# Slot tables, warm-up count and wkv transposes of a one-core cross-attention and quantised FFN kernel

## The chip, the cores and the metric

The kernel runs on one core of a Trainium2 chip. Its time is the device time of one launch in microseconds, the median of several runs. The profile is of one execution and shows five engines: TensorE (PE, with its weight loads as PEld), VectorE (DVE), ScalarE (ACT), GpSimd (POOL) and SyncE (SP), which issues most DMAs.

## What is computed

A layer norm and cross-attention with 16 heads of 16 dimensions, then a layer norm and a gated FFN with ternary weights and quantised activations. x is (16, 56, 256), the context (16, 1500, 64), of which the causal mask leaves the first 56 rows. All is float32 at the interface.

```python
def xattn(q, latent_kv, Wq, Wkv_expand, Wout):          # q = layernorm(x)
    qp = q @ Wq.T
    k, v = jnp.split(latent_kv @ Wkv_expand.T, 2, axis=-1)
    scores = jnp.einsum('bhqd,bhkd->bhqk', qh, kh) * inv_sqrt_d   # heads split off
    scores = jnp.where(causal, scores, jnp.finfo(scores.dtype).min)
    attn = jax.nn.softmax(scores, axis=-1)
    return (attn @ vh, heads joined) @ Wout.T
def quant_weight(w):
    scale = jnp.mean(jnp.abs(w)) + EPS
    return jnp.clip(jnp.round(w / scale), -1.0, 1.0), scale
def quant_act(x):
    s = jnp.max(jnp.abs(x), axis=-1, keepdims=True) / 127.0 + EPS
    return jnp.clip(jnp.round(x / s), -128.0, 127.0), s
x = x + xattn(layernorm(x), ctx, Wq, Wkv, Wout)
x = x + qlinear(silu(qlinear(y, w_gate)) * qlinear(y, w_up), w_down)   # y = layernorm(x)
```

## The kernel before

The 896 tokens are 7 tiles of 128 rows; the 16 batches are 8 pairs. Work is cut into slots, numbered -1 to 17. Each engine has one program, a loop over the slots, in which each helper does its part for the tile or pair whose turn it is. Engines run in order; semaphores between them carry the data dependences. So the tables at the top of the file (which odd job stands in which slot, and who reads it) set the order on every engine, and a job that waits holds up all that stands behind it on its engine.

Slots 0 to 7 are the attention stage. On TensorE a slot holds, in this order: the scores of pair s (`scores`), the transpose of the attention output of pair s-2 (`aT`), the transposes of the shifted scores of pair s-1 (`tr`), the odd jobs of the slot (`MISC_JOBS` and what is appended to it), the output projection `op` where `OP_SLOTS` has one, and the products of pair s-1 with v (`pv`). VectorE takes maxima and subtracts, divides by the sums (`divide_by_sums`), and does the statistics. ScalarE does the exponentials, which read the transposes out of PSUM, and copies most other banks to SBUF. GpSimd normalises, widens keys over heads and rounds.

The odd jobs are: `wkvT`, `wqT`, `woT` (weight transposes), `ctxT` (context), `xT` t (a normalised tile), `q` p0 p1 (queries of pairs p0 to p1), `k`, `v`, `mean` w (the mean magnitude of weight w, from `asum`), `xqT` (quantised tokens). Every such product is written to one of four PSUM banks in turn (`bank0` to `bank3`), by its number in the order. Product n waits until product n-4 has been read. `VECTOR_READS` lists the jobs that VectorE reads; ScalarE reads the others, after the exponentials of the slot. `SUB_BEHIND` says how many of VectorE's reads of a slot stand ahead of the subtraction.

`LN1_SLOTS` says where tiles are normalised the first time, `ABS_SLOTS` where and on which engine the magnitudes of a weight are summed, `MEAN_SLOTS` where its mean is taken. `invert_weight_scale` on VectorE closes the slot of a mean and waits for ScalarE's copy of it. `ROUND_SLOTS` and `SIGN_SLOTS` place the rounding (GpSimd) and the sign (ScalarE) of the weights, `WIDENINGS` the key widenings on GpSimd.

Slots 8 to 17 are the gated stage: gate and up products into `sc`, silu on ScalarE, the gating product and the token maximum on VectorE, rounding on GpSimd, transposes, down product. `FINISHER` says who adds the residual.

Ahead of slot 0 TensorE multiplies zeros (`warm_up`), `WARM_PRODUCTS` times and more behind the jobs in `WARM_MORE`. `SYNC_LOADS` and `ACT_LOADS` are the two DMA queues; `hold` makes SyncE wait for wkv before it issues the second x load.

Of the kernel before, what the change touches and what calls it, by code (L numbers as in the profile page):

```python
# [9 lines left out]
P = 128  # L10
# [27 lines left out]
MISC_JOBS = {-1: [('wkvT', 0), ('wkvT', 1), ('ctxT', 0), ('xT', 0), ('wqT', 0), ('k', 0, (0, 1), (0, 1)), ('ctxT', 1), ('q', 0, 1),
      ('k', 1, (0, 4), (1,))],
 0: [('k', 0, (1, 4), (0,)), ('xT', 1), ('k', 0, (1, 4), (1,)), ('q', 1, 2), ('k', 1, (0, 4), (0,)), ('v', 0), ('v', 2),  # L40
     ('xT', 3), ('xT', 2)],
 1: [('q', 2, 4), ('xT', 5)],
 2: [('v', 1), ('v', 3)],
 3: [('xT', 4), ('woT', 0), ('xT', 6), ('q', 4, 6)],
 4: [],
 5: [('q', 6, 8)]}
# [13 lines left out]


FINISHER = ['gpsimd', 'gpsimd', 'gpsimd', 'gpsimd', 'vector', 'vector', 'vector']

def xattn_ffn(nc, x, ctx_512, wq, wkv, wout, w_gate, w_up, w_down, out):
    B, S, C = x.shape
# [11 lines left out]
    Q = 64  # L88
# [56 lines left out]
    with ExitStack() as ctx:  # L145
# [10 lines left out]
        wkv_sb = sb("wkv_sb", [P, 4, L])  # L156
# [22 lines left out]
        ident = sb("ident", [P, P])  # L179
        ident_h = sb("ident_h", [P, P], F16)  # L180
# [41 lines left out]
        wkv_in, wq_in, wo_in = sem("wkv_in"), sem("wq_in"), sem("wo_in")  # L222
# [59 lines left out]
        def const(eng, name):  # L282
            eng.wait_ge(const_ready, CONSTS.index(name) + 1)
# [27 lines left out]

        def load(eng, name):
            kind, i = (name[:-1], int(name[-1])) if name[-1].isdigit() else (name, 0)
            if kind == "hold":
                eng.wait_ge(wkv_in, 16)
                return
            if kind == "x":
                a, b = X_PARTS[i]
                eng.dma_start(x_sb[:, a:b, :], x_v[:, a:b, :]).then_inc(x_in[i], 16)
            elif kind == "ctx":  # L320
                eng.dma_start(ctx_sb[S // 2 * i:S // 2 * i + S // 2, :, :],
                              ctx_512[i::4, 0:S, :].rearrange("b (k e) l -> k b (e l)", e=2)).then_inc(ctx_in, 16)
            elif kind == "wkv":
                eng.dma_start(wkv_sb[:, :, :], wkv.rearrange("(p o) c -> p o c", o=4)).then_inc(wkv_in, 16)
            elif kind == "wq":
                eng.dma_start(wq_sb[:, :, :], wq.rearrange("(o p) c -> p o c", p=P)).then_inc(wq_in, 16)
            elif kind == "wo":
                eng.dma_start(wo_sb[:, :, :], wout.rearrange("(o p) c -> p o c", p=P)).then_inc(wo_in, 16)
            else:
                w = (w_gate, w_up, w_down)[i]  # L330
                eng.dma_start(wf_sb[:, i, :].rearrange("p (a c) -> p a c", c=w.shape[1]),
                              w.rearrange("(a p) c -> p a c", p=P)).then_inc(wf_in[i], 16)

        def read_misc(eng, copy, job):
            n = misc_no[job]
            kind, i = job[0], job[1]
            bank = MI[n % NB]
            eng.wait_ge(misc_written, n + 1)
            if kind == "wkvT":
                last = copy(wkvT[:, C * i:C * i + C], bank[:, 0:C])  # L340
            elif kind == "ctxT":
                last = copy(ctxT[:, KT // 2 * i:KT // 2 * i + KT // 2].rearrange("l (k e) -> l e k", e=2),
                            bank[:, 0:KT // 2].rearrange("l (e k) -> l e k", e=2))
# [22 lines left out]
            elif kind == "xT":  # L366
                last = copy(xnT[:, :, P * i:P * i + P], bank[:, 0:C].rearrange("p (i o) -> p i o", i=HALVES))
# [47 lines left out]
        def _(pool):  # L415
            def done(ins):
                ins.then_inc(const_ready, 1)

            def diagonal(ap, base, cols):
                return nc.gpsimd.affine_select(out=ap, in_=ap, compare_op=ALU.not_equal, fill=1.0, base=base,  # L420
                                               pattern=[[-1, cols]], channel_multiplier=1)
# [474 lines left out]
        def _(pe):  # L896
            def mm(*a, **k):
                return nc.tensor.matmul(*a, **k)  # L898
# [25 lines left out]
            def write_misc(job):  # L924
# [247 lines left out]
```

## Time and profile before

| | us |
|---|---|
| median of 3 runs | 91.38 |
| lowest, highest | 91.22, 92.11 |
| profiled execution | 91.38 |
| its span in the profile | 89.6 |
| TensorE busy | 79.8 |
| VectorE busy | 71.2 |
| ScalarE busy | 54.2 |
| GpSimd busy | 50.5 |

The span runs from the first to the last instruction that the profiler saw; 1.8 us of the execution lie around it. Busy times are sums over the span, so they don't say which engine sets the pace in which stage. The granted clock of TensorE is 1.00 in each slice of the page.

### The profile page before, as it was taken

The numbers are of one execution on the slowest core, as the hardware profiler recorded it, in microseconds if no ns is written. First come the engines' busy times: TensorE is split into PE (matmuls) and PEld (weight loads), VectorE is DVE, ScalarE is ACT, GpSimd is POOL, SyncE is SP. The second block draws the span as 40 slices with busy tenths as digits, with TensorE's granted clock in tenths as the row PEclk, the third lists the DMA queues.
The fourth block names the chain that finished last, engine by engine and source line by source line (L and its number), as shares of the span: only waits on it lengthen the run. The fifth ranks groups of instructions, "written<-read, shape, count | busy, mean of one in ns | idle before, by whom it ended". The sixth has DMA issues, their size and how long they took to land.

```text
span 89.6 us, 2477 instructions
## 1 busy us (share of the span) xinstructions
PE 79.8 (89%) x908; PEld 56.7 (63%) x908; DVE 71.2 (79%) x176; ACT 54.2 (60%) x96; POOL 50.5 (56%) x106
## 2 busy tenths in 40 slices
PE   4999999999999999999999994999764979998580
PEld 1367655788787887879778774745232646765360
DVE  4738988894695898989489994668999999999650
ACT  0610345699179859825969642978382869886400
POOL 5630378639708974669479626080648646559610
PEclk9999999999999999999999999999999999999999
DMA  1788999810000000028009090000000000101133
GB/s 27 215 269 258 320 377 368 334 48 0 7 0 11 4 0 0 0 58 187 0 13 228 19 215 0 7 0 0 0 0 0 0 0 4 59 11 55 59 117 117
DMA packets 11747, 7.59 MB, mean 85 GB/s; under 512 B 6552, under 2 KB 11480, under 8 KB 11736
## 3 DMA queue, kind: packets, MB, share of 16 engines
q1 hardware_dynamic: 11068, 6.93, 26.1%
q10 hardware_dynamic: 668, 0.51, 1.9%
q8 instruction: 7, 0.11, 0.6%
q14 instruction: 4, 0.03, 0.1%
HBM read 4.95 MB, written 0.92 MB: 65 GB/s over the span
## 4 chain that ended last, share of the span: by engine, by line
PE 69%; DVE 16%; ACT 6%; issue 3%; POOL 2%; POOLq 1%; DVEq 0%; ACTq 0%
PE bank L898 35%; PE sc L898 20%; PE bank L1029 7%; DVE h_sb L810 5%; DVE amax L817 4%; PE bank L1053 3%; ACT tern L596 2%; PE bank L1110 2%; ACT v_wide L569 1%; DVE shifted L724 1%; POOLq L145 1%; PE bank L965 1%; ACT pT L384 1%; PE bank L957 1%; ACT wf_sb L616 1%
## 5 line engine op out<-in xcount | busy, mean ns | idle before, releaser
L898 PE MATMUL sc<-wT,xqT 128*128 128x512 bf16 x56 | 13.9, 380 | 3.0 <-DVE h_sb L810 3.0
L307 POOL TENSOR_SCALAR wf_sb<-h_sb,r_tok 128x512 f32<-128x512 f32 x13 | 9.1, 715 | 10.0 <-DVE r_tok L831 10.0
L616 ACT ACTIVATE wf_sb<-sc,s_out 128x512 f32<-128x512 f32 x14 | 9.7, 689 | 5.5 <-PE sc L898 2.7
L810 DVE SCALAR_TENSOR_TENSOR h_sb<-sc,s_out,wf_sb 128x512 f32<-128x512 f32 x14 | 9.9, 740 | 1.1 <-ACT wf_sb L616 1.1
L457 POOL TENSOR_SCALAR veps<-mv 128x1 f32<-128x1 f32 x13 | 2.5, 190 | 14.3 <-DVE mv L678 9.4
L898 PEld LDWEIGHTS sc<-wT,xqT 128*128 128x128 bf16 x56 | 4.9, 98 | 8.9 <-DVE h_sb L810 5.0
L715 DVE TENSOR_REDUCE mx<-sc 128x16 f32<-128x896 f32 x8 | 8.7, 1088 | 2.1 <-PE sc L898 2.0
L898 PEld LDWEIGHTS bank<-v_wide,pT 128*64 128x64 f32 x256 | 8.1, 138 | 2.4 <-issue 2.2
L898 PE MATMUL bank<-v_wide,pT 128*64 128x34 f32 x256 | 9.0, 225 | 0.1
L817 DVE TENSOR_REDUCE amax<-h_sb 128x1 f32<-128x1024 f32 x7 | 8.5, 1220 | 0.2
L724 DVE TENSOR_TENSOR shifted<-sc,mx 128x896 f32<-128x896 f32 x8 | 8.7, 1083 | 0.1
L1029 PE MATMUL bank<-ident,shifted 128*128 128x128 f32 x64 | 8.3, 273 | 0.0
L569 ACT ACTIVATE hT<-bank 128x1024 bf16<-128x1024 f16 (+1 forms) x7 | 6.7, 962 | 2.5 <-PE bank L1110 1.8
L384 ACT ACTIVATE pT<-bank 128x448 f32<-128x448 f32 x16 | 7.9, 545 | 0.6
L569 ACT ACTIVATE attnT<-bank 128x224 f32<-128x224 f32 x8 | 2.9, 358 | 8.1 <-PE bank L1053 8.0
L898 PE MATMUL bank<-woT,attnT 128*128 128x256 f32 x28 | 7.5, 389 | 0.0
L898 PE MATMUL sc<-k_wide,qT 64*64 64x224 f32 x128 | 7.4, 349 | 0.0
L1029 PEld LDWEIGHTS bank<-ident,shifted 128*128 128x128 f32 x64 | 7.2, 141 | 0.3 <-issue 0.3
L898 PE MATMUL bank<-xnT,wqT 128*128 128x224 f32 (+1 forms) x40 | 7.4, 327 | 0.0
L464 POOL TENSOR_TENSOR rstd<-veps,minus_half 128x1 f32<-128x1 f32 x13 | 7.1, 549 | 0.0
L898 PE MATMUL bank<-wdT,hT 128*128 128x256 bf16 x56 | 7.1, 273 | 0.0
L605 ACT ACTIVATE tern<-wf_sb,minus_magic 128x1024 bf16<-128x1024 f32 x6 | 6.7, 1148 | 0.2 <-POOL wf_sb L524 0.2
(109 smaller groups left out, 167.6 us busy)
## 6 DMA issues: line engine op xcount, KB each, us to landing
wf_sb<-in_L_ffn_w_gate_dram SPq DMA_DIRECT2D x1, 1024.0 KB, 8.9
wf_sb<-in_L_ffn_w_up_dram SPq DMA_DIRECT2D x1, 1024.0 KB, 10.9
wf_sb<-in_L_ffn_w_down_dram SPq DMA_DIRECT2D x1, 1024.0 KB, 13.0
out_dram<-k_wide SPq DMA_DIRECT2D x7, 128.0 KB, 1.7
x_sb<-in_x_dram SPq DMA_DIRECT2D x1, 512.0 KB, 6.5
wq_sb<-in_L_xattn_Wq_dram ACTq DMA_DIRECT2D x1, 256.0 KB, 3.6
x_sb<-in_x_dram SPq DMA_DIRECT2D x1, 256.0 KB, 3.5
wo_sb<-in_L_xattn_Wout_dram SPq DMA_DIRECT2D x1, 256.0 KB, 9.1
```

Source lines behind the costliest of these rows:

```text
L307: ops.tensor_scalar(h_int[:, t % 2, c, :], h_sb[:, t % 3, GC * c:GC * c + GC], r_tok[:, 1, t:t + 1], CODED, ALU.mult, ALU.add).then_inc(hi ...
L384: last = nc.scalar.activation(pT[:, i % 2, n0:n0 + 4 * 2 * S].rearrange("p (m b q) -> p m b q", m=4, b=2), bank[:, :].rearrange("p (m b q) ...
L464: nc.gpsimd.tensor_tensor(rstd[:, i:i + 1], veps[:, i:i + 1], minus_half[:, 0:1], ALU.pow).then_inc(rstd_ready, 1)
L569: return nc.scalar.activation(dst, src, ACT.Copy, scale=scale, bias=bias)
L605: nc.scalar.activation(tern[:, w, cols], wf_sb[:, w, cols], ACT.Sign, bias=minus_magic[:, :]).then_inc(tern_ready, 1)
L616: nc.scalar.activation(g_sb[:, t % 2, GC * c:GC * c + GC], SC[:, j % 4, :], ACT.Silu, scale=s_out[:, 0, t:t + 1]).then_inc(silu_ready, 1)
L715: nc.vector.tensor_reduce(mx[:, u % R, :].rearrange("p (r h) -> p r h", r=2), scores_of(u), axis=AX_X, op=ALU.max).then_inc(max_ready, 1)
L724: nc.vector.tensor_tensor(shifted[:, u % R, :, 0:S].rearrange("p (r h) k -> p r h k", r=2), scores_of(u), mx[:, u % R, :].rearrange("p (r ...
L810: nc.vector.scalar_tensor_tensor(h_sb[:, t % 3, cols], SC[:, j % 4, :], s_out[:, 1, t:t + 1], g_sb[:, t % 2, cols], ALU.mult, ALU.mult).th ...
L817: nc.vector.tensor_reduce(amax[:, 1, t:t + 1], h_sb[:, t % 3, :], axis=AX_X, op=ALU.max, apply_absolute_value=True).then_inc(h_amax_ready, 1)
L898: return nc.tensor.matmul(*a, **k)
L1029: last = nc.tensor.transpose(bank[:, P * m:P * m + P], shifted[:, u % R, h0:h0 + 2, :].rearrange("p h k -> p (h k)"), ident[:, :])
```

## The change

Tables: odd jobs, their slots and readers are given in another order. The second and third `xT` move from slot 0 to slot 1, all four readings of v are ScalarE's, tile 5 is transposed in slot 3, the means are taken in slots 2, 3 and 4 in place of 1, 4 and 4, and the gate weights' magnitudes are summed by VectorE in slot 1, the up weights' by ScalarE in slot 2. The first rounding and sign pass, the key widenings, one output projection (slot 10 to 9) and two `xqT` jobs move too, and GpSimd finishes tile 4. Code: `hold` is gone; the wkv transposes are 8 products of 128 columns where there were 16 of 64, written to PSUM in runs, and the copy to SBUF scatters them; each k product waits for both of them; `ident_h` is built ahead of the first rstd on GpSimd; nine warm-up products stand where there were six.

```diff
-OP_SLOTS = [3, 4, 5, 6, 7, 8, 10]
+OP_SLOTS = [3, 4, 5, 6, 7, 8, 9]
-XQ_SLOTS = [5, 6, 7, 9, 11, 12, 13]
-LN1_SLOTS = {-1: [1, 2, 3, 4], 0: [5], 1: [], 2: [6], 3: []}
-ABS_SLOTS = {(0, 'scalar'): [0], (3, 'scalar'): [2], (3, 'vector'): [1]}
-MEAN_SLOTS = [1, 4, 4]
+XQ_SLOTS = [5, 6, 7, 8, 10, 12, 13]
+LN1_SLOTS = {-1: [1, 2], 0: [3], 1: [4], 2: [5], 3: [6]}
+ABS_SLOTS = {(1, 'vector'): [0], (2, 'scalar'): [1], (3, 'scalar'): [2]}
+MEAN_SLOTS = [2, 3, 4]
...
-WARM_PRODUCTS = 6
+WARM_PRODUCTS = 9
...
-SYNC_LOADS = ['x0', 'ctx0', 'ctx1', 'hold', 'x1', 'x2', 'f0', 'wo0', 'f1', 'f2']
+SYNC_LOADS = ['x0', 'ctx0', 'ctx1', 'x1', 'x2', 'f0', 'wo0', 'f1', 'f2']
...
-                last = copy(wkvT[:, C * i:C * i + C], bank[:, 0:C])
+                last = copy(wkvT[:, :].rearrange("l (p o) -> l o p", o=4)[:, 2 * i:2 * i + 2, :],
+                            bank[:, 0:2 * P].rearrange("l (o p) -> l o p", o=2))
...
-                    for o in range(4):
+                    for o in range(2):
                         for c in range(2):
-                            last = mm(bank[Q * c:Q * c + Q, o:C:4], wkv_sb[:, o, :], ident[:, Q * i:Q * i + Q],
+                            last = mm(bank[Q * c:Q * c + Q, P * o:P * o + P], wkv_sb[:, 2 * i + o, :], ident[:, :],
                                       start=True, stop=True)
...
-                    wait_read(pe, ("wkvT", 0), ("ctxT", 0), *[("ctxT", 1)] * (j1 > 2))
+                    wait_read(pe, ("wkvT", 0), ("wkvT", 1), ("ctxT", 0), *[("ctxT", 1)] * (j1 > 2))
```

TensorE in slot 1, before, from the scores to the products with v (`ident,xn_sb` is an xT job, `xnT,wqT` a q job, `asum,mean_w` a mean):

```order
L898 MATMUL sc<-causal,sel 64x448 x4
L898 MATMUL sc<-k_wide,qT 64x224 x8
L1029 MATMUL bank2<-ident,shifted 128x128 x4
L1029 MATMUL bank3<-ident,shifted 128x128 x4
L898 MATMUL bank0<-xnT,wqT 128x224 x4
L965 MATMUL bank1<-ident,xn_sb 128x128 x2
L898 MATMUL bank2<-asum,mean_w 128x1
L898 MATMUL bank3<-v_wide,pT 64x34 x16
```

And now:

```order
L889 MATMUL sc<-causal,sel 64x448 x4
L889 MATMUL sc<-k_wide,qT 64x224 x8
L1020 MATMUL bank0<-ident,shifted 128x128 x4
L1020 MATMUL bank1<-ident,shifted 128x128 x4
L956 MATMUL bank2<-ident,xn_sb 128x128 x2
L956 MATMUL bank3<-ident,xn_sb 128x128 x2
L889 MATMUL bank0<-xnT,wqT 128x224 x4
L889 MATMUL bank1<-v_wide,pT 64x34 x16
```

The two transposes that the q product reads now stand directly ahead of it, in the same slot; tile 5 and the mean have left it.

ScalarE at the turn of slots 0 and 1, before, from the last k bank of slot 0 to the end of slot 1 (pT is an exponential, v_wide a reading of v):

```order
L569 ACTIVATE kT<-bank1 128x448
L569 ACTIVATE v_wide<-bank2,parity_mask 128x32x16 x2
L569 ACTIVATE xnT<-bank0 128x2x128
L569 ACTIVATE xnT<-bank1 128x2x128
L596 ACTIVATE tern,asum<-wf_sb 128x2048
L384 ACTIVATE pT<-bank2 128x448
L384 ACTIVATE pT<-bank3 128x448
L569 ACTIVATE qT<-bank0 128x2x4x56
L569 ACTIVATE xnT<-bank1 128x2x128
L569 ACTIVATE w_scale<-bank2 128x1
```

And now:

```order
L560 ACTIVATE kT<-bank2 128x448
L560 ACTIVATE qT<-bank1 128x2x2x56
L560 ACTIVATE v_wide<-bank2,parity_mask 128x32x16 x2
L560 ACTIVATE v_wide<-bank3,parity_mask 128x32x16 x2
L375 ACTIVATE pT<-bank0 128x448
L375 ACTIVATE pT<-bank1 128x448
L560 ACTIVATE xnT<-bank2 128x2x128
L560 ACTIVATE xnT<-bank3 128x2x128
L560 ACTIVATE qT<-bank0 128x2x4x56
```

The second reading of v came to ScalarE, the sum of magnitudes went, and the xnT copies stand behind the exponentials.

VectorE, before, from the subtraction of slot 1 to the division of slot 3 (w_inv is `invert_weight_scale`, rden and attn are `divide_by_sums`):

```order
L724 TENSOR_TENSOR shifted<-sc,mx 128x16x56
L799 RECIPROCAL w_inv<-w_scale 128x1
L735 RECIPROCAL rden<-bank3 128x16
L739 TENSOR_TENSOR attn<-bank3,rden 128x256
L715 TENSOR_REDUCE mx<-sc 128x16
L724 TENSOR_TENSOR shifted<-sc,mx 128x16x56
L675 BN_STATS stats<-x_sb 128x6
L678 BN_AGGR mv<-stats 128x2
L735 RECIPROCAL rden<-bank1 128x16
L739 TENSOR_TENSOR attn<-bank1,rden 128x256
```

And now, from slot 1's sum of magnitudes on:

```order
L699 TENSOR_REDUCE asum<-wf_sb 128x1
L726 RECIPROCAL rden<-bank1 128x16
L730 TENSOR_TENSOR attn<-bank1,rden 128x256
L706 TENSOR_REDUCE mx<-sc 128x16
L715 TENSOR_TENSOR shifted<-sc,mx 128x16x56
L666 BN_STATS stats<-x_sb 128x6
L669 BN_AGGR mv<-stats 128x2
L790 RECIPROCAL w_inv<-w_scale 128x1
L726 RECIPROCAL rden<-bank0 128x16
L730 TENSOR_TENSOR attn<-bank0,rden 128x256
```

The first w_inv moved from ahead of slot 2's division to ahead of slot 3's.

## Rows read from the trace of the kernel before

**Rows 1.** The page: TensorE's busy time, and DMA busy in 40 slices (tenths).

```profile
PE 79.8 (89%) x908; PEld 56.7 (63%) x908; DVE 71.2 (79%) x176; ACT 54.2 (60%) x96; POOL 50.5 (56%) x106
...
DMA  1788999810000000028009090000000000101133
```

**Rows 2.** The chain of waits, start of the span: start us, us, what.

```profile
1.27 2.74 PE sc L898 x6
4.01 1.57 PE bank L898 x32
5.58 0.75 PE sc L898 x3
```

**Rows 3.** The page's DMA issues: KB and us to landing.

```profile
wq_sb<-in_L_xattn_Wq_dram ACTq DMA_DIRECT2D x1, 256.0 KB, 3.6
```

**Rows 4.** Timeline of SP's queue (start us, us, engine line op): loads x1, x2.

```profile
3.60 0.92 SPq L319 DMA_DIRECT2D x_sb<-in_x_dram  x2
```

**Rows 5.** Timeline of TensorE, end of slot 0 and slot 1.

```profile
16.97 0.66 PE L965 MATMUL bank<-ident,xn_sb 128*128 128x128 f32 x4
17.55 0.38 PE L898 MATMUL sc<-causal,sel 64*64 64x448 bf16 x4
...
19.55 1.68 PE L898 MATMUL bank<-xnT,wqT 128*128 128x224 f32 x8
...
21.80 1.13 PE L898 MATMUL bank<-v_wide,pT 128*64 128x34 f32 x32
```

**Rows 6.** Timeline of ScalarE in slots 2 and 3.

```profile
26.31 2.47 ACT L569 ACTIVATE v_wide<-bank,parity_mask 128x512 f32<-128x512 f32 x4 [0.49 <-PE bank L898]
...
29.24 0.98 ACT L384 ACTIVATE pT<-bank 128x448 f32<-128x448 f32 x2
30.33 0.60 ACT L569 ACTIVATE woT<-bank 128x512 f32<-128x512 f32 x1
30.83 0.38 ACT L569 ACTIVATE xnT<-bank 128x256 f32<-128x256 f32 x1
...
33.80 1.90 ACT L596 ACTIVATE tern<-wf_sb 128x2048 bf16<-128x2048 f32 x1
```

**Rows 7.** Timeline of VectorE, slots 1 to 2; in brackets idle before and releaser.

```profile
22.46 0.16 DVE L799 RECIPROCAL w_inv<-w_scale 128x1 f32<-128x1 f32 x1 [1.26 <-ACT w_scale L569]
...
23.26 0.42 DVE L739 TENSOR_TENSOR attn<-bank,rden 128x256 f32<-128x256 f32 x1
```

**Rows 8.** The chain of waits, slots 2 to 6.

```profile
22.93 1.07 PE sc L898 x20
...
24.36 0.87 PE bank L1029 x8
...
27.33 1.07 PE sc L898 x20
...
30.53 3.67 PE bank L898 x44
34.21 1.07 PE sc L898 x20
...
44.85 1.07 PE sc L898 x20
```

**Rows 9.** Timeline of GpSimd, first and last step of a layer norm.

```profile
19.17 0.19 POOL L457 TENSOR_SCALAR veps<-mv 128x1 f32<-128x1 f32 x1 [1.70 <-DVE mv L678]
...
20.35 0.55 POOL L470 TENSOR_SCALAR xn_sb<-x_sb,negm,rstd 128x256 f32<-128x256 f32 x1 [0.21 <-POOL rstd L464]
```

**Rows 10.** The chain of waits, slot 10: first small step, gating products.

```profile
66.27 0.33 DVE amax L771
...
67.82 1.31 DVE h_sb L810 x2
```

**Rows 11.** Timeline of GpSimd, its last instruction.

```profile
84.68 0.72 POOL L536 TENSOR_TENSOR k_wide<-k_wide,x_sb 128x256 f32<-128x256 f32 x1
```

**Rows 12.** Timeline of VectorE, tile 5 finished.

```profile
86.15 0.48 DVE L853 SCALAR_TENSOR_TENSOR k_wide<-bank,s_out,x_sb 128x256 f32<-128x256 f32 x1 [0.45 <-PE bank L898]
```

More of the change, by code:

```diff
@@ L21 @@
 DN0 = HT0 + 1
-OP_SLOTS = [3, 4, 5, 6, 7, 8, 10]
+OP_SLOTS = [3, 4, 5, 6, 7, 8, 9]
 AMAX_SLOTS = [4, 5, 6, 7, 8, 10, 11]
-XQ_SLOTS = [5, 6, 7, 9, 11, 12, 13]
-LN1_SLOTS = {-1: [1, 2, 3, 4], 0: [5], 1: [], 2: [6], 3: []}
-ABS_SLOTS = {(0, 'scalar'): [0], (3, 'scalar'): [2], (3, 'vector'): [1]}
-MEAN_SLOTS = [1, 4, 4]
-ROUND_SLOTS = [2, 3, 4, 4, 5, 5]
-SIGN_SLOTS = [3, 4, 5, 5, 6, 6]
-WARM_PRODUCTS = 6
-WARM_MORE = {('ctxT', 0): 1, ('wkvT', 1): 3}
+XQ_SLOTS = [5, 6, 7, 8, 10, 12, 13]
+LN1_SLOTS = {-1: [1, 2], 0: [3], 1: [4], 2: [5], 3: [6]}
@@ L32 @@
+ABS_SLOTS = {(1, 'vector'): [0], (2, 'scalar'): [1], (3, 'scalar'): [2]}
+MEAN_SLOTS = [2, 3, 4]
+ROUND_SLOTS = [3, 3, 4, 4, 5, 5]
+SIGN_SLOTS = [4, 4, 5, 5, 6, 6]
+WARM_PRODUCTS = 9
+WARM_MORE = {('wkvT', 1): 3, ('ctxT', 0): 1}
 X_PARTS = [(0, 1), (1, 3), (3, 7)]
-SYNC_LOADS = ['x0', 'ctx0', 'ctx1', 'hold', 'x1', 'x2', 'f0', 'wo0', 'f1', 'f2']
+SYNC_LOADS = ['x0', 'ctx0', 'ctx1', 'x1', 'x2', 'f0', 'wo0', 'f1', 'f2']
 ACT_LOADS = ['wkv0', 'ctx2', 'ctx3', 'wq0', 'tables']
 K_FIRST, K_REST, K_ALL = (0, 1), (1, 4), (0, 4)
[L38 to L46, printed above, removed]
@@ L51 @@
-VECTOR_READS = [('k', 0, (0, 1), (0, 1)), ('k', 0, (1, 4), (1,)), ('xT', 4), ('v', 2), ('wkvT', 0), ('xT', 0), ('xT', 1), ('ctxT', 0),
- ('wqT', 0), ('q', 1, 2)]
-SUB_BEHIND = {0: 3, 1: 4, 2: 4, 3: 4}
+MISC_JOBS = {-1: [('wkvT', 0), ('wkvT', 1), ('ctxT', 0), ('wqT', 0), ('k', 0, K_FIRST, (0, 1)), ('xT', 0), ('q', 0, 1), ('ctxT', 1)],
+             0: [('xT', 1), ('k', 0, K_REST, (0,)), ('k', 1, K_ALL, (0,)), ('k', 0, K_REST, (1,)), ('k', 1, K_ALL, (1,)),
+                 ('q', 1, 2), ('v', 0), ('v', 2)],
+             1: [('xT', 2), ('xT', 3), ('q', 2, 4)],
+             2: [('v', 1), ('v', 3)],
+             3: [('woT', 0), ('xT', 4), ('xT', 5), ('q', 4, 6)],
+             4: [('xT', 6)],
+             5: [('q', 6, 8)]}
@@ L62 @@
+VECTOR_READS = [('wkvT', 1), ('ctxT', 0), ('k', 0, K_FIRST, (0, 1)), ('k', 0, K_REST, (1,)), ('k', 1, K_ALL, (1,))]
+SUB_BEHIND = {0: 2, 1: 2}
 WIDE = [('k', 0, K_FIRST, (0, 1)), ('k', 0, K_REST, (0,)), ('k', 0, K_REST, (1,))]
 KEY_GROUPS = [[], [(0, 2), (2, 4)]]
-WIDENINGS = {0: [], 1: [(1, 1, 1)], 2: [(1, 1, 0)], 3: [(1, 0, 1), (1, 0, 0)]}
+WIDENINGS = {2: [(1, 0, 0), (1, 1, 0)],
+             3: [(1, 0, 1), (1, 1, 1)]}
 ROUNDER = [('gpsimd', 'gpsimd'), ('gpsimd', 'gpsimd'), ('gpsimd', 'gpsimd'), ('gpsimd', 'gpsimd'), ('gpsimd', 'gpsimd'),
- ('gpsimd', 'gpsimd'), ('vector', 'gpsimd')]
@@ L71 @@
-FINISHER = ['gpsimd', 'gpsimd', 'gpsimd', 'gpsimd', 'vector', 'vector', 'vector']
+           ('gpsimd', 'gpsimd'), ('vector', 'gpsimd')]
+FINISHER = ['gpsimd', 'gpsimd', 'gpsimd', 'gpsimd', 'gpsimd', 'vector', 'vector']
 def xattn_ffn(nc, x, ctx_512, wq, wkv, wout, w_gate, w_up, w_down, out):
@@ L313, in load @@
             kind, i = (name[:-1], int(name[-1])) if name[-1].isdigit() else (name, 0)
-            if kind == "hold":
-                eng.wait_ge(wkv_in, 16)
-                return
             if kind == "x":
@@ L453, in _ @@
             const(pool, "causal")
+            link(nc.gpsimd.memset(ident_h[:, :], 0.0))
+            done(diagonal(ident_h[:, :], 0, P))
             def moments_to_factors(i):
@@ L484, in _ @@
                                         ALU.pow).then_inc(rstd_first, 1)
-            link(nc.gpsimd.memset(ident_h[:, :], 0.0))
-            done(diagonal(ident_h[:, :], 0, P))
             first_layer_norm(-1)
```

## The prediction

> **What bounds the kernel now.** I read the page first: TensorE is busy for 89% of the span, and the DMA engines only in the first 17 us and around the weight transposes [rows 1]. The chain of waits says more than the average. From the first warm-up product to about 51 us it is almost wholly products on TensorE, one behind the other. From about 60 to 82 us it is VectorE, with the gating product and the maximum over the gated values. So two stages with two limits. In the first (slots -1 to 7, attention) any time in which TensorE stands still is added to the end, since nothing later has slack to give it back. In the second TensorE may wait.
>
> That makes the changed tables a question about TensorE's order. Each slot is a round: scores of one pair of batches, transposes of the last pair's scores, the slot's odd jobs, the products with v (operands v_wide and pT). A slot ends where the next scores start, and the chain has those starts: 22.93, 27.33, 34.21 and 44.85 us for slots 2, 3, 4 and 6 [rows 8], and 17.55 for slot 1 [rows 5]. Against these I set the changed order, walked slot by slot with the durations of this profile. In-order engines and four banks make such a walk possible: a job's product waits for the read of the job four before it, and for the operands it names.
>
> **Start, up to the scores of slot 1.** Removed and added: six warm-up products become nine, the 16 small products that transpose wkv become 8 of twice the width, the wait ("hold") ahead of the second x load goes. The six warm-ups take 2.74 us, 0.46 each, and the three later ones 0.25 each [rows 2]: the first level is 1.2 GHz, the later 2.4. Three more cost 0.75 at the later level and 1.37 at the first. The wkv products took 1.57 us in 32 records, 49 ns each [rows 2]. If time follows columns they stay at 1.57; if it follows the count they halve to 0.8. So this step lies between -0.05 (0.75 - 0.8) and +1.37; I take +0.2, near the lower end, as the warm-ups behind the wkv products are at the higher level already and part of the three added may be too.
>
> The records of wkv are 49 ns for 64 columns, those of the products with v 35 ns for 34 columns (1.13 us in 32 [rows 5]): not far above, so both halves of the range stay open. The Trainium skill (SBUF — State Buffer, section on the DMA port swizzle) says that non-contiguous PSUM access slows matmuls much; before wrote every fourth float, after writes runs. By it the saving would be at the 0.8 end and the start about 0.1 us early, the sum 0.3 lower. The same place charges an SBUF access for every new 16-byte line, which the two wkvT copies now pay; no row here shows that size.
>
> Order at the start: ('xT', 0) now stands behind the first k product and its read passes to ScalarE; ('q', 0, 1) stands right behind it, so TensorE waits for a copy of 0.38 us [rows 6] and its signals: 0.5. ('xT', 1) now comes first in slot 0, right behind the scores, and waits for GpSimd's normalised tile: 0.3, between 0 and 0.6 (four GpSimd steps from the moments to the tile take 20.90 - 19.17 = 1.73 us [rows 9], and the moments come as late as before). In exchange ('xT', 2) and ('xT', 3), 0.66 us [rows 5], have left slot 0. Scores of slot 1: 17.55 - 0.66 + 0.2 + 0.5 + 0.3 = 17.9 us. So 0.35 late, with 0.66 us of transposes still to do. Moving ident_h ahead of the first rstd on GpSimd delays the first tile by some 0.6 us, which costs nothing: that tile is now wanted a product and a half later than before.
>
> **Slot 1.** Before, v job 2 was read by VectorE, beside ScalarE's v job 0. Now ScalarE reads both: four instructions, 2.47 us [rows 6]. The v products end at 17.9, so ScalarE is on them until 20.4. ('xT', 3) needs the bank of v job 2: 20.45 (before, this transpose was done in slot 0), and tile 3 is normalised just then too, since its moments now stand behind the subtraction. Then ScalarE owes two exponentials (0.98) and two xnT copies (0.7) before ('q', 2, 4) may run, because its operands are exactly these copies: 20.4 + 0.98 + 0.7 = 22.1. TensorE has nothing in between. Then q 1.65 [rows 5] and products with v 1.1: slot 2 starts at 24.9 against 22.93, +2.0. In before ScalarE had the sum of magnitudes of the gate weights here instead; the change hands that to VectorE, behind its subtraction and off TensorE's way, but the time won is taken by the v reads.
>
> **Slot 2.** TensorE: scores 1.07 and attn transpose 0.36 to 26.35 (22.93 to 24.36), score transposes 0.87 [rows 8] to 27.2, v 1.1, mean some 0.2 (estimated as its operand's read), products with v 1.1 to 29.6, +2.3 against 27.33. Here VectorE gets a new wait. The mean of the gate weights moved from slot 1 to slot 2, behind v jobs 1 and 3 on ScalarE: 28.3 + 2.47 + 0.2 = 31.0. VectorE's w_inv waits for it at the end of slot 2; in before that same wait, behind one small copy, was 1.26 us [rows 7]. Queued behind it on VectorE is the division for pair 1.
>
> **Slot 3.** That division, possible at 29.6, is done at 31.2 + 0.7 = 31.9 (its second step is 0.42 us [rows 7], the reciprocal ahead of it an estimated 0.3 with its signal). TensorE is through its scores at 30.7 and waits 1.2 us for attn. ScalarE after 31.0 sums the up weights' magnitudes, moved here from VectorE in slot 3 (1.90 and a read of the sum, to 33.0 [rows 6]). Behind it: attnT 0.4, exponentials 0.98, woT 0.55, and now two xnT copies 0.65 [rows 6]: 35.5. Only then can ('q', 4, 6) start, since tiles 4 and 5 are both transposed in this slot and both are its operands; in before tile 5 had been done in slot 1 and tile 4's copy was VectorE's. TensorE would be ready at 34.1: 1.4 lost. Then q, output projection and products with v, 3.67 us together in the chain [rows 8], and the mean 0.2: 39.4 against 34.21, +5.2.
>
> **Slots 4 to 7.** Both orders are nearly the same. ('xT', 6) moves in, one mean out. The first rounding of weights moves behind y 0 on GpSimd and the first sign pass from slot 3 to 4, where ScalarE waits until about 43.5 and is free again at 45.4, before the next attnT read at 45.9: hidden, but by only 0.5 us. Pair 3's division ends 0.15 behind TensorE's scores. Slot 6 starts at 50.25 against 44.85 [rows 8]: +5.4. Slots 6 and 7 repeat and keep +5.4. The key widenings, all in slots 2 and 3 on GpSimd, are done by 34 us for scores at 39.4 and 50.25. Weight transposes by DMA finish several us before their use.
>
> **Gated stage.** ('xqT', 3) and ('xqT', 4) come one slot earlier, 0.1 us of TensorE and one small copy on ScalarE in its gap before the first silu. Output projection 6 moves from slot 10 to 9. In before its three VectorE steps were interleaved with the token maxima: seven small steps from 66.27 to 67.82, 1.55 us [rows 10], each hiding the wait of another for its own result. Split over two slots the groups wait for themselves. An estimate from that row: nothing at least, 0.6 at most if five of the steps pay some 0.12 more; I take +0.3. VectorE is the bound there, so it counts. Finishing tile 4 passes to ScalarE and GpSimd: GpSimd's last add ends at 85.40 [rows 11] and a fifth puts it at 86.1, before tile 5 leaves VectorE at 86.6 [rows 12]; the last two outputs go out as before: nothing.
>
> **Sum.** Profiled execution 91.38 us (span 89.6 and 1.8 around it), which is also the median. 91.4 + 5.4 + 0.3 = **97.1 us**. By stage: start 0.35, slot 1 1.65, slot 2 0.3, slot 3 2.9, slots 4 to 5 0.2, gated 0.3.
>
> **Rivals.**
> Half: one of the two q waits is smaller. Such a walk sets every copy at full length, and a queue that is ready a little earlier gives back the slot-3 chain first. For it: TensorE has some slack at the mean and woT. Against it: the copies are operands, not banks. Without slot 3's 2.9 and its share: 91.4 + 2.8 = 94.2. Chance 0.2.
>
> Late wq: without the hold, the second and third x loads (issued at 3.60 in before [rows 4], now at about 2.1, behind the ctx loads) share the DMA engines with wq, which took 3.6 us from its issue to land [rows 3], at 5.9. The DMA engines are 7 to 8 tenths busy then [rows 1]. ('wqT', 0) is wanted at 7.3, earlier than before relative to q. If wq's time doubled it would land at 9.5, 2.2 late; half of that is likelier: 97.1 + 1.3 = 98.4. The Trainium skill (DMA: Bandwidth & Descriptors, section on queues, rings and completion order) has each DMA engine taking turns between the queues with work, packet by packet; by that rule wq keeps about half of the engines whatever SP has issued, which is this doubling at worst. Chance 0.15.
>
> Reads hidden: ScalarE and VectorE catch up because TensorE's products stretch, and only start and gated terms remain: 91.4 + 0.35 + 0.3 = 92.0. That the chain before 22 us already runs through ScalarE once without TensorE losing more than some tenths speaks for it, the placing of the copies right before q against. Chance 0.06.
>
> Faster: the wkv step is the one mechanism. If the products were bound by their count and their scattered writing, they fall to 0.8 or below, the earlier x loads bring tiles 1 and 2 so that no wait is left in slots 0 and 1, and the slot-3 wait is covered: 91.4 - 0.8 = 90.6. It decides only if the reads of v on ScalarE take less than the 2.47 us of the row by half. Chance 0.03.
>
> **Chances.** Forecast, 96 to 98: 0.5. Beyond 99, several terms at their upper ends: 0.06. The range from 94.0 to 99.0 takes in the forecast, half and late wq. About 1% (0.9 us) is what a measurement of this kernel can tell from no change. Slower by more 0.92, within 0.05, faster 0.03.
>
> **What the profile of the changed kernel would show.** Slot 1: a gap on TensorE of over 1 us ahead of the 224-column products, ended by ScalarE's xnT copy. Slot 3: a gap ahead of the attn transpose, ended by VectorE, whose w_inv waited about 2 us for ScalarE's w_scale; a second gap ahead of the q product, again ended by xnT. Score starts near 24.9, 29.6, 39.4 and 50.3 us. Afterwards gaps as in before, and VectorE bound from 66 to 88 us. I am wrong if TensorE stays 99% busy to 40 us, or if the first scores start after 12 us (wq).

## The result, and the profile after

The changed kernel takes 96.93 us (median of 4 runs, 96.61 to 97.08) against 91.53 (91.22 to 92.11) for the kernel before on the same chip: a ratio of 1.058 with a 95% interval of 1.054 to 1.063, so 5.4 us slower. The profiled span grew from 89.6 to 95.3 us. Over 21 executions of the changed kernel the times ran from 96.51 to 97.52 us, so a difference of a few tenths between two variants below says nothing by itself. A few executions fell in a slower state with a lower mean granted clock (0.95 to 0.98), and the times below leave them out.

The page of the kernel after, its lines that answer to [rows 1] and [rows 3]:

```profile
PE 79.4 (83%) x895; PEld 56.7 (60%) x895; DVE 68.4 (72%) x169; ACT 57.1 (60%) x103; POOL 51.4 (54%) x107
...
DMA  1799999200000000000811826000000000011123
...
wq_sb<-in_L_xattn_Wq_dram ACTq DMA_DIRECT2D x1, 256.0 KB, 5.7
```

TensorE's busy time is the same to 0.4 us, and its share fell from 89 to 83%: the time went into standing still, not into work. The load of wq takes 5.7 us instead of 3.6.

The chain of waits of the kernel after (start us, us, what), slots 1 to 6, which answers to [rows 8]:

```profile
22.44 2.81 PE bank L889 x40
25.25 1.07 PE sc L889 x20
...
31.15 1.43 ACT tern L587
...
33.15 1.01 ACT pT L375 x2
...
34.65 0.56 ACT xnT L560 x2
...
35.45 3.90 PE bank L889 x46
39.35 1.07 PE sc L889 x20
...
50.04 1.07 PE sc L889 x20
```

Slot 2 starts 2.32 us later than before (25.25 against 22.93), slot 4 5.14 later (39.35 against 34.21), slot 6 5.19 later (50.04 against 44.85). Ahead of slot 4 the chain now runs through ScalarE (from 31.15), where before it was TensorE alone. Ahead of slot 2 it runs through ScalarE in both kernels. The chain of the kernel before has there:

```profile
17.07 1.30 ACT v_wide L569 x2
...
20.79 0.88 ACT pT L384 x2
```

But TensorE had other products to do meanwhile, and stood still for only 0.14 us ahead of the products with v (21.66 to 21.80). Which instruction waits for which stands in the timeline of TensorE of the same kernel (the bracket is idle time and its releaser):

```profile
8.03 0.66 PE L948 MATMUL bank<-ident,wq_sb 128*128 128x128 f32 x4 [0.48 <-DMA wq_sb<-in_L_xattn_Wq_dram]
...
10.20 1.12 PE L889 MATMUL bank<-xnT,wqT 128*128 128x112 f32 x8 [0.52 <-issue]
...
11.96 0.38 PE L889 MATMUL sc<-causal,sel 64*64 64x448 bf16 x4
...
13.45 1.87 PE L889 MATMUL bank<-ctxT,wkvT 64*128 64x336 f32 x8
16.21 1.15 PE L889 MATMUL bank<-xnT,wqT 128*128 128x112 f32 x8 [0.89 <-ACT k_wide L339]
...
18.21 0.37 PE L889 MATMUL sc<-causal,sel 64*64 64x448 bf16 x4
...
20.95 0.44 PE L956 MATMUL bank<-ident,xn_sb 128*128 128x128 f32 x2 [0.38 <-ACT v_wide L560]
22.44 1.75 PE L889 MATMUL bank<-xnT,wqT 128*128 128x224 f32 x8 [1.05 <-ACT xnT L560]
...
25.18 0.38 PE L889 MATMUL sc<-causal,sel 64*64 64x448 bf16 x4
...
32.11 0.41 PE L1044 MATMUL bank<-ident,attn 128*128 128x128 f32 x2 [1.07 <-DVE attn L730]
...
35.45 1.75 PE L889 MATMUL bank<-xnT,wqT 128*128 128x224 f32 x8 [1.18 <-ACT xnT L560]
...
39.28 0.38 PE L889 MATMUL sc<-causal,sel 64*64 64x448 bf16 x4
```

Each product with causal (x4, 0.38) opens a slot, so the differences of their starts are the lengths of slots. They are the measure in everything below, for they leave out what happened earlier. Slot 0 starts at 11.96, slot 1 at 18.21, slot 2 at 25.18, slot 3 at 29.90, slot 4 at 39.28. In the kernel before slot 0 starts at 10.96, slot 1 at 17.55 [rows 5], and slots 2, 3 and 4 at:

```profile
22.86 0.38 PE L898 MATMUL sc<-causal,sel 64*64 64x448 bf16 x4
...
27.26 0.38 PE L898 MATMUL sc<-causal,sel 64*64 64x448 bf16 x4
...
34.14 0.38 PE L898 MATMUL sc<-causal,sel 64*64 64x448 bf16 x4
```

Three gaps of over 1 us stand in slots 1 and 3.

What ScalarE does ahead of the two xnT releases (timeline of ScalarE, kernel after):

```profile
18.42 2.48 ACT L560 ACTIVATE v_wide<-bank,parity_mask 128x512 f32<-128x512 f32 x4 [0.68 <-PE bank L889]
20.76 0.99 ACT L375 ACTIVATE pT<-bank 128x448 f32<-128x448 f32 x2
21.60 0.70 ACT L560 ACTIVATE xnT<-bank 128x256 f32<-128x256 f32 x2
...
30.97 0.18 ACT L560 ACTIVATE w_scale<-bank 128x1 f32<-128x1 f32 x1
31.02 1.94 ACT L587 ACTIVATE tern<-wf_sb 128x2048 bf16<-128x2048 f32 x1
33.15 1.01 ACT L375 ACTIVATE pT<-bank 128x448 f32<-128x448 f32 x2
...
34.47 0.72 ACT L560 ACTIVATE xnT<-bank 128x256 f32<-128x256 f32 x2
```

It is without a pause in slot 1 from 18.42 to 22.3, and in slot 3 from w_scale to 35.2, apart from 0.2 us. The gap ahead of the attn transpose has its cause in VectorE's timeline, the same wait as in [rows 7], 0.76 us longer:

```profile
31.19 0.16 DVE L790 RECIPROCAL w_inv<-w_scale 128x1 f32<-128x1 f32 x1 [2.02 <-ACT w_scale L560]
...
31.54 0.42 DVE L730 TENSOR_TENSOR attn<-bank,rden 128x256 f32<-128x256 f32 x1
```

### The profile page after: what moved, and what is told of

Same layout as the page of the kernel before. It is cut to its first block, busy times and chain, and to the rows that moved or that the text cites. A ratio compares the mean times of both kernels' runs of the same rounds, so it can differ in the third digit from the quotient of the medians.

```text
span 95.3 us, 2459 instructions
## 1 busy us (share of the span) xinstructions
PE 79.4 (83%) x895; PEld 56.7 (60%) x895; DVE 68.4 (72%) x169; ACT 57.1 (60%) x103; POOL 51.4 (54%) x107
## 4 chain that ended last, share of the span: by engine, by line
PE 45%; DVE 24%; ACT 12%; issue 8%; DMA 6%; ACTq 2%; POOL 1%; DVEq 0%
PE bank L889 26%; DVE amax L808 9%; PE sc L889 8%; DVE h_sb L801 7%; DMA wq_sb<-in_L_xattn_Wq_dram 6%; PE bank L1020 6%; ACT v_wide L560 4%; PE bank L1044 3%; ACT pT L375 2%; ACT k_wide L339 2%; ACT tern L587 2%; DVE s_tok L815 1%; ACT xnT L560 1%; DVE shifted L715 1%; ACTq L311 1%
## 5 line engine op out<-in xcount | busy, mean ns | idle before, releaser
L889 PEld LDWEIGHTS bank<-xnT,wqT 128*128 128x128 f32 x40 | 6.2, 190 | 5.0 <-issue 3.4
```

## The experiments

Every kernel was timed beside the kernel before on the same chip; the medians of before were 91.5 to 91.8 us in these comparisons, so the ratios (the changed kernel's is 1.058) compare best. The lengths of slots are from one profile each. Edits are against the changed kernel unless it says before.

**v job 2 back on VectorE.**

```diff
-VECTOR_READS = [('wkvT', 1), ...
+VECTOR_READS = [('v', 2), ('wkvT', 1), ...
```

> The changed kernel with one job handed back: the second v bank of slot 0 is read by VectorE (behind its subtraction) and no longer by ScalarE. Theory: in slot 1 two things end at the same time, the v reads on ScalarE and tile 3 on GpSimd; taking one away leaves the other, and VectorE's read pushes tile 3's moments back by 1.4 us. So the q product of slot 1 starts at 22.5 us as before the edit and the time stays at 96.9 (96.6 to 97.2). Rival, that the v reads alone hold slot 1: the four copies of 2.48 us become two, q starts 1.2 us earlier, 95.7.

Measured: 97.48 us (97.42 and 97.53), ratio 1.063 [1.055, 1.071], above the expected range. Slot 1 became longer, 7.88 us against 6.97. Timeline of VectorE, then of TensorE, of this kernel:

```profile
18.12 1.41 DVE L647 TENSOR_SCALAR v_wide<-bank,parity_mask 128x512 f32<-128x512 f32 x2 [0.51 <-PE bank L889]
19.44 0.41 DVE L666 BATCH_NORM_STATS2 stats<-x_sb 128x6 f32<-128x256 f32 x1
```

```profile
22.01 0.41 PE L956 MATMUL bank<-ident,xn_sb 128*128 128x128 f32 x2 [1.80 <-POOL xn_sb L463]
22.98 1.75 PE L889 MATMUL bank<-xnT,wqT 128*128 128x224 f32 x8 [0.56 <-ACT xnT L560]
```

The expectation had tile 3's moments behind this read on VectorE, but took 1.4 us for the delay and left out that the read must first wait for its product (0.51). Counted from the start of the slot the moments come 1.92 us later than in the changed kernel (19.44 with the slot at 17.84, against 17.89 with the slot at 18.21), and the tile is there at 22.0. So the q product waits longer than the reads on ScalarE made it wait.

**The same, with tile 3's statistics one slot earlier.**

```diff
-LN1_SLOTS = {-1: [1, 2], 0: [3], 1: [4], ...
+LN1_SLOTS = {-1: [1, 2, 3], 0: [], 1: [4], ...
```

> As the run with the v bank read by VectorE, and tile 3 is normalised ahead of slot 0 too. Theory: both holders of slot 1 are gone; ScalarE is free at 19.7, exponentials to 20.7, xnT copies to 21.4, q at 21.5 in place of 22.4, and all behind it moves: 96.0 (95.7 to 96.3). Rival, that slot 1's wait is given back at VectorE's sum of magnitudes or in slot 3: 96.9.

Measured: 96.26 us (95.98 to 96.65), ratio 1.050 [1.044, 1.056]. Timeline of TensorE, slot 1 (6.17 us, 0.80 shorter than in the changed kernel):

```profile
18.08 0.37 PE L889 MATMUL sc<-causal,sel 64*64 64x448 bf16 x4
...
21.51 1.75 PE L889 MATMUL bank<-xnT,wqT 128*128 128x224 f32 x8 [0.84 <-ACT xnT L560]
...
24.25 0.38 PE L889 MATMUL sc<-causal,sel 64*64 64x448 bf16 x4
```

So the read and the tile belong together: the first alone costs 0.9 in this slot, both give 0.8. The tile alone was not run; in the changed kernel GpSimd has it ready at 20.31, ahead of the bank that its transpose waits for (20.95). A wait of 0.84 for the xnT copies stays.

**The same read moved in the kernel before** (there to ScalarE):

```diff
-VECTOR_READS = [..., ('xT', 4), ('v', 2), ('wkvT', 0), ...
+VECTOR_READS = [..., ('xT', 4), ('wkvT', 0), ...
```

> The kernel before with one part of the change: ScalarE reads the second v bank of slot 0. Theory: ScalarE's queue there (v reads, xnT, sum of magnitudes, exponentials) already ends just in time for the products with v of slot 1 at 21.80; 1.2 us more on it are 1.2 us of TensorE's wait: 92.9 (92.5 to 93.3). Rival, that TensorE's own products hide it: 91.6.

Measured: 92.81 us (92.24 to 93.19), ratio 1.012 [1.006, 1.018]. Slot 1 grew from 5.31 to 6.49 us, so this one read costs 1.18 in the old order. The path there is another than in the new order: the sum of magnitudes stands behind the reads on ScalarE, and what comes late are the exponentials ahead of the products with v (5.43 us into the slot, 4.25 before), not the xnT copies. ScalarE's reads of both v jobs stand in one row there (timeline of ScalarE), 2.47 us as in the walk:

```profile
16.86 2.47 ACT L569 ACTIVATE v_wide<-bank,parity_mask 128x512 f32<-128x512 f32 x4 [0.49 <-PE bank L898]
```

**The mean of the gate weights a slot later.**

```diff
-MEAN_SLOTS = [2, 3, 4]
+MEAN_SLOTS = [3, 3, 4]
```

> The changed kernel with the first mean in slot 3 (means in 3, 3, 4), so that VectorE no longer waits for it at the end of slot 2. Theory: the gap of 1.07 us ahead of the attn transpose in slot 3 vanishes, but ScalarE still sums the up weights' magnitudes until 32.9 and copies until 35.4, so the q product starts where it did and the second gap grows by what the first gave back: 96.9 (96.6 to 97.2). Rival, that the gap is on the path by itself: 95.9.

Measured: 97.32 us (96.87 to 97.63), ratio 1.066 [1.058, 1.074] (1.061 by the medians): no gain. Timeline of TensorE, slot 3:

```profile
30.39 0.44 PE L1044 MATMUL bank<-ident,attn 128*128 128x128 f32 x2
...
33.02 0.88 PE L956 MATMUL bank<-ident,xn_sb 128*128 128x128 f32 x4 [0.88 <-ACT attnT L560]
35.07 1.75 PE L889 MATMUL bank<-xnT,wqT 128*128 128x224 f32 x8 [1.18 <-ACT xnT L560]
```

The gap ahead of the attn transpose is gone, as the theory says. In its place the tile transposes wait 0.88 for a bank that ScalarE has not read, since it is still summing magnitudes, and the q product waits 1.18 as ever. Slots 2 and 3 together take 14.21 us (14.10 in the changed kernel).

**The up weights' magnitudes back on VectorE in slot 3** (their mean with them into slot 4):

```diff
-ABS_SLOTS = {(1, 'vector'): [0], (2, 'scalar'): [1], (3, 'scalar'): [2]}
-MEAN_SLOTS = [2, 3, 4]
+ABS_SLOTS = {(1, 'vector'): [0], (3, 'vector'): [1], (3, 'scalar'): [2]}
+MEAN_SLOTS = [2, 4, 4]
```

> The changed kernel with the up weights' magnitudes summed by VectorE in slot 3 (as in the kernel before) and the means in slots 2, 4, 4. ScalarE loses 1.9 us at the end of slot 2, VectorE's wait for the first mean stays. Theory: now the attn transpose, held by that wait until 32.1, is what ScalarE waits for; attnT at 32.5, q at 35.2: 96.6 (96.3 to 96.9). Rival, that the sum of magnitudes alone makes the wait of slot 3: q at 34.1, 95.5.

Measured: 96.95 us (96.66 to 97.41), ratio 1.058 [1.051, 1.064]. Slot 3 is 0.41 us shorter (8.97), slot 4 0.44 longer (5.21), and the time does not move, where 0.3 less was expected. ScalarE is free earlier, but its copy of attnT now waits 1.40 us for the attn transpose, which VectorE still holds.

**Both.** The same ABS_SLOTS, with MEAN_SLOTS = [3, 4, 4].

> The changed kernel with both: the first mean in slot 3 (means in 3, 4, 4) and the up weights' magnitudes summed by VectorE. Theory: each alone frees next to nothing since the other's chain ends at nearly the same time; both together let ScalarE copy attnT at 31.5 and q of slot 3 start at 34.1, where TensorE still waits for two xnT copies: 95.5 (95.2 to 95.9). Rival, that the two gains simply add: 96.6 at best.

Measured: 95.70 us (95.36 to 95.73), ratio 1.042 [1.037, 1.048], 1.2 less than the changed kernel. Timeline of TensorE:

```profile
29.51 0.38 PE L889 MATMUL sc<-causal,sel 64*64 64x448 bf16 x4
...
33.73 1.75 PE L889 MATMUL bank<-xnT,wqT 128*128 128x224 f32 x8 [0.96 <-ACT xnT L560]
...
37.55 0.38 PE L889 MATMUL sc<-causal,sel 64*64 64x448 bf16 x4
```

Slots 2 and 3 take 12.44 us, 1.66 less, and slot 4 gives 0.44 back. Two chains ran side by side to the same q product: VectorE's wait for w_scale, and ScalarE's pass over 2048 columns. Either alone gives nothing in the time, both together 1.2.

**The hold back in SP's queue.**

```diff
-SYNC_LOADS = ['x0', 'ctx0', 'ctx1', 'x1', ...
+SYNC_LOADS = ['x0', 'ctx0', 'ctx1', 'hold', 'x1', ...
```

> The changed kernel with the wait for wkv ahead of the second x load put back. Theory: wq took 5.7 us to land beside the x loads and 3.6 without them; it lands at 5.9 again, TensorE loses its wait of some 0.6 us ahead of the wq transposes, and everything behind moves: 96.3 (96.1 to 96.6). Rival, that slot 0's waits (the bank held by ScalarE's four widened copies, tile 1 on GpSimd) swallow it: 96.9.

Measured: 97.02 us (96.53 to 97.32), ratio 1.057 [1.053, 1.062], the time of the changed kernel, so the expected gain of 0.6 did not come and the rival's 96.9 did. Timeline of TensorE:

```profile
1.27 4.02 PE L892 MATMUL sc<-tern 128*128 128x512 bf16 x9 [1.27 <-DVE tern L654]
5.22 1.44 PE L892 MATMUL bank<-ident,wkv_sb 128*64 128x128 f32 x16
```

By its page wq lands in 3.6 us again, and nobody waits for it, but the nine warm-ups take 4.02 us in this execution and the wkv products 1.44, where the changed kernel's timeline has 3.60 and 1.09, so its transposes start at 8.10, no earlier. In the three profiles with the hold the wq transposes start at 7.71 to 8.38, in the seven of the changed kernel and its variants with nine warm-ups and no hold at 7.68 to 8.47. The 0.48 us that TensorE waits for wq in the changed kernel's profile is worth nothing in the median here. That the later end of the first products swallows it, and not slot 0's waits as the rival had it, is read from these profiles.

**Six warm-up products.** WARM_PRODUCTS = 6.

> The changed kernel with six warm-up products in place of nine. Theory: the three warm-ups only fill time until TensorE's clock rises and until wq has landed (8.0 us in the changed kernel), so the wqT transposes start at 8.0 with six as with nine: 96.9 (96.5 to 97.2), with wkv products of about 1.25 us as in the kernel before with the new transposes. Rival, that each warm-up counts: 0.8 us earlier, 96.1.

Measured: 96.74 us (96.46 to 96.98), ratio 1.056 [1.051, 1.061], 0.2 less than the changed kernel and within the spread of either. Timeline of TensorE:

```profile
3.94 1.98 PE L889 MATMUL bank<-ident,wkv_sb 128*64 128x128 f32 x16
...
7.78 0.66 PE L948 MATMUL bank<-ident,wq_sb 128*128 128x128 f32 x4 [0.20 <-DMA wq_sb<-in_L_xattn_Wq_dram]
```

The wkv products come 0.85 us earlier than in the changed kernel (3.94 against 4.79) and take 0.9 longer (1.98 against 1.09): what three warm-ups fewer save, the products behind them give back.

**The wkv form alone, put into the kernel before.**

```diff
-                    for o in range(4):
+                    for o in range(2):
...
-                            last = mm(bank[Q * c:Q * c + Q, o:C:4], wkv_sb[:, o, :], ident[:, Q * i:Q * i + Q],
+                            last = mm(bank[Q * c:Q * c + Q, P * o:P * o + P], wkv_sb[:, 2 * i + o, :], ident[:, :],
```

with the copy into wkvT and the wait of the k products from the change.

> The kernel before with the new wkv transposes alone (8 products of 128 columns, PSUM written in runs, copies of 0.62 us in place of 0.4, k waits for both). Theory: the products fall from 1.57 to about 1.0 us and TensorE reaches slot 0 about 0.5 us earlier: 91.0 (90.8 to 91.3). Rival, that the loads of x (tile 3 lands at 10.6) or the copies hold the start anyway: 91.5.

Measured: 91.73 us (91.19 to 92.34, 12 runs) beside 91.81, ratio 1.000 [0.997, 1.004]. The 0.5 us expected did not come; the rival's 91.5 is nearer. So the new form of the wkv transposes, tried in the kernel before, is neutral, and the loss lies in the rest of the change: the tables, and perhaps the place of ident_h, which no run moved back.

**Gated stage as before.**

```diff
-OP_SLOTS = [3, 4, 5, 6, 7, 8, 9]
-XQ_SLOTS = [5, 6, 7, 8, 10, 12, 13]
-FINISHER = ['gpsimd', 'gpsimd', 'gpsimd', 'gpsimd', 'gpsimd', 'vector', 'vector']
+OP_SLOTS = [3, 4, 5, 6, 7, 8, 10]
+XQ_SLOTS = [5, 6, 7, 9, 11, 12, 13]
+FINISHER = ['gpsimd', 'gpsimd', 'gpsimd', 'gpsimd', 'vector', 'vector', 'vector']
```

> The changed kernel with its gated stage put back: output projection 6 in slot 10, xqT jobs in slots 9 and 11, tile 4 finished by VectorE. Theory: 0.3 us less on VectorE's chain, 96.6. Rival, that the move is hidden: 96.9; rival, that VectorE's extra finish costs 0.5: 97.1.

Measured: 96.72 us (96.08 to 97.38), ratio 1.054 [1.049, 1.061]. In the traces the stretch from the first gating product of slot 9 to the last instruction of VectorE is 26.22 us here (66.42 to 92.64) and 26.49 in the changed kernel (66.16 to 92.65): 0.27. From slot 6's scores on it is 42.25 us here (50.39 to 92.64) and 42.68 in the changed kernel (49.97 to 92.65): 0.43. In the times it is 0.2, less than they can tell.

**Slots 1 to 3 and the hold together:** v job 2 with tile 3's statistics, magnitudes and mean both, and the hold.

> The changed kernel with the four suspected holders undone at once: v bank on VectorE, tile 3 normalised ahead of slot 0, first mean in slot 3 and up weights' magnitudes on VectorE (means 3, 4, 4), hold put back. Theory: slot 1's 0.8 and slot 3's 1.2 us come from different places on TensorE's chain and add: 96.9 - 2.0 = 94.9 (94.5 to 95.3), of which hold gives nothing or 0.3. Rival, that ScalarE or VectorE becomes the next bound in slot 2 and takes part of it: above 95.3.

Measured: 94.87 us (94.59 to 95.48), ratio 1.036 [1.030, 1.042]. Slots 1 and 3 are 6.16 and 8.04 us. The gains of slot 1 (0.8) and slots 2 to 4 (1.2) add up to the 2.1 found, within the noise.

**Also tile 5 out of slot 3,** on top of the last: tile 5 transposed at the end of slot 1, tile 4 ahead of wo, and all first statistics in the slots of the kernel before (`LN1_SLOTS`):

```diff
-             1: [('xT', 2), ('xT', 3), ('q', 2, 4)],
+             1: [('xT', 2), ('xT', 3), ('q', 2, 4), ('xT', 5)],
...
-             3: [('woT', 0), ('xT', 4), ('xT', 5), ('q', 4, 6)],
+             3: [('xT', 4), ('woT', 0), ('q', 4, 6)],
```

> As the kernel with the four holders undone, and the operands of slot 3's q product made earlier: tile 5 transposed in slot 1, tile 4 ahead of wo in slot 3 (tiles 1 to 4 normalised ahead of slot 0, 5 in slot 0, 6 in slot 2). Theory: of TensorE's last wait of 0.9 us in slot 3 one xnT copy (0.3) and the woT copy (0.5) go: 0.8 less than that kernel, 94.1 (93.6 to 94.5). Rival, that the bank of the score transposes and not the operand holds q: no gain.

Measured: 94.27 us (93.79 to 94.75), ratio 1.028 [1.021, 1.035]. Timeline of TensorE:

```profile
20.47 0.60 PE L959 MATMUL bank<-ident,xn_sb 128*128 128x128 f32 x4
21.91 1.75 PE L892 MATMUL bank<-xnT,wqT 128*128 128x224 f32 x8 [0.84 <-ACT xnT L563]
...
32.60 1.75 PE L892 MATMUL bank<-xnT,wqT 128*128 128x224 f32 x8 [0.30 <-issue]
```

Slot 3 falls to 7.16 us, with 0.30 left of its q wait; slot 1 takes 0.22 back for the transpose. What still stands in slot 1 are the transposes of tiles 2 and 3 (0.60) and, right behind them, the wait for their copies (0.84); before had these tiles in slot 0 and the mean's product (0.37) here instead. By starts, q begins 3.43 us into the slot (before 2.00), and the mean with the wait behind it took 0.51 before: 1.43 - 0.51 = 0.92 of the 1.07 us by which slot 1 is longer than before (6.38 against 5.31). That is read from one trace and was not tried.

## Why the prediction was right, point by point

The forecast was 97.1 us, measured 96.93. The total is closer than its parts: the misses below, up to 0.4 us, are of both signs and cancel. Each step against the trace, by lengths of slots:

- Start: predicted 0.35, measured 0.66 (18.21 against 17.55). The step was mis-sized, and by luck two larger errors inside it nearly cancelled. By its terms the first scores start near 10.7 (10.96 + 0.2 + 0.5, less 0.95 for a k product that moves into slot 0); they start at 11.96, just short of the 12 us that it named as a sign of being wrong, and in three profiles of variants past it (12.12 to 12.40). The warm-ups end 0.85 us later and the wkv products give back 0.54, together 0.3 where 0.2 was taken, and the wait for wq is 0.48, which I had put into a rival. Some 0.7 more is in small pieces, the largest that q's wait for the copy of tile 0 costs 0.74 where 0.5 was taken. Slot 0 is then 1.0 shorter than by the terms: its four k products (8 records) take 1.87 us where the same products took 3.44 by their starts in before. Of that 0.89 is lost at once to a wait I had missed, q's for the bank that ScalarE reads in four k_wide copies. The 0.3 for xT(1) did not appear.
- Slot 1: predicted 1.65, measured 1.66 (6.97 against 5.31). The steps are there: the transpose of tile 3 waits for v_wide, then exponentials and xnT copies to 22.3 (predicted 22.1), then q. The experiments on v job 2 show the read as a cause in both orders, 0.80 back when it leaves ScalarE (with tile 3 ahead), 1.18 lost when it comes to ScalarE in before, there by the exponentials. The other half of the 1.66 is the placing of tiles 2 and 3 right ahead of q, by the last trace and untried. The prediction's opening has the old chain as almost wholly products on TensorE up to 51 us; it runs through ScalarE from 17.07 to 21.66, as its third rival says, so there was no slack on ScalarE for one more read.
- Slot 2: predicted 0.3, measured 0.32.
- Slot 3: predicted 2.9, measured 2.50 (9.38 against 6.88). Both gaps are there and both a little shorter: 1.07 where 1.2 was said, 1.18 where 1.4 was said. I had written of them as two losses to be added. They are, in the changed kernel; but undoing either cause alone gives nothing in the time (97.3 and 96.95), since the other chain holds the same product.
- Slots 4 and 5: predicted 0.2, measured 0.05 (10.69 against 10.64).
- Gated stage: predicted 0.3, measured 0.44 (42.61 us from slot 6 to VectorE's last instruction, by the chain, against 42.17). The trace of the experiment that puts this stage back gives back 0.43: 0.27 behind the first gating product of slot 9, which is the split of the small steps, and 0.16 ahead of it. There the `xqT` job stands that moved into slot 8 (0.11 us of TensorE), a term that the prediction names and does not add. The times are too coarse for either.
- Finisher: predicted nothing. GpSimd's last addition ends at 91.7, VectorE's at 93.1 us, so the last is still VectorE's, as in [rows 12].

The measured terms sum to 5.6 and the spans differ by 5.7.

The rivals: Half falls, since both q waits stand. Late wq was half true: wq does land late (5.7 us; 5.1 to 6.1 in the profiles without the hold, 3.5 to 3.6 in those with it), but TensorE loses at most 0.48 to it in any of these profiles, nothing in three, and putting the hold back did not move the time. The rule that I took from the Trainium skill (DMA: Bandwidth & Descriptors, section on queues, rings and completion order), turns between the queues, bounds it at a doubling if packets are alike; the trace has 1.6 times. No run here shows the turns themselves. Reads hidden falls with the three gaps, and Faster with the kernel before that got the wkv form: 1.000.

What stays open: of the 2.8 us between the best variant and before, slot 1's 1.07 has a place and the gated stage's 0.44 a run, slots 3 and 4 keep 0.28 and 0.40 that no run took apart, and the start in that profile is 0.93 late. Of this 0.67 is how much later its first scores come than in the profile of the kernel with the four holders undone, whose products up to there are the same: the clock's own scatter (below).

## What to carry to other kernels

In a kernel whose engines run fixed orders, walk the stage slot by slot with the durations of the old trace, and list for each product its operands and the job that last held its bank; here the walk sized both gaps of slot 3 to within 0.25 us and slot 1 to 0.01, and missed the start by 0.3 only because errors of 1.3 and 1.0 us cancelled. The place where it fails is the second chain just behind the first: before moving a read to another engine, look what is queued behind it there. When taking one cause away brings nothing, try it together with the next before calling it innocent: here two edits were worth 0 and 0, and 1.2 us together.

## What the runs showed of the hardware

**The clock's rise scatters.** Behind the same nine warm-up products the wkv products began between 4.63 and 5.22 us from profile to profile, and the 16 of them took 1.09 to 1.72 us in TensorE's timeline, while the page shows the granted clock at full in the slices of the start. So the level is read here from the lengths of products, and that it is the clock is inferred. With six warm-ups they took 1.98. The six first products of before took 0.46 us each and later ones 0.25 [rows 2], its two levels of 1.2 and 2.4 GHz. The moment of the rise moves, and with it a few tenths of a kernel's time that no edit explains: in the three profiles with the hold, whose products are the same up to there and where nobody waits for wq, the wq transposes start at 7.71, 8.10 and 8.38.

**Small DMA beside large ones.** 256 KB on ScalarE's queue took 3.5 to 3.6 us when SP's x loads were held back, and 5.1 to 6.1 when they were not.

**Neighbouring k products in different halves.** Timeline of TensorE, kernel before; the k products with 336 and 448 columns stand apart, a pair of records at a time:

```profile
10.01 1.02 PE L898 MATMUL bank<-ctxT,wkvT 64*128 64x448 f32 x2
...
12.03 0.83 PE L898 MATMUL bank<-ctxT,wkvT 64*128 64x336 f32 x2
```

Each of the two rows comes a second time, so eight records take 3.70 us. In the kernel after they are neighbours, alternating between partitions 0 to 63 and 64 to 127, and the eight take 1.87 (13.45 above), half. That fits two products at a time, each in its half of the array; the Trainium skill (TensorEngine Tiling (Array Packing), Key Properties) says that different tiles can load weights and multiply in parallel. A fixed cost of each product that neighbours hide does not explain it alone: by their starts 336 columns took 0.76 to 0.79 us and 448 took 0.94 to 0.95, about 1.5 ns a column, and at that rate the 1568 columns would take an estimated 2.4 us one after another. No run changed this alone, so it is inferred.

**Copies with a 16-byte step.** The copy out of PSUM into wkvT writes every fourth float now. VectorE's took 0.62 us (0.42 before), ScalarE's 0.63 (0.38 before), for 128 x 256 floats. This agrees with the direction of the rule on 16-byte lines that the prediction took from the Trainium skill (SBUF — State Buffer, section on the DMA port swizzle); it hid behind other work. The other half of that rule, faster products into contiguous PSUM, could not be told from the clock's scatter.
